# One-hot rows, copies and loop form of the tree stage in a language model tower

**Trace summary.** The page is one execution under the profiler, slowest core; times in us unless marked ns, Lnnn a source line. Parts: engine busy times, 40 slices in busy tenths (PEclk is TensorE's granted clock), DMA queues, the critical chain, the costliest instruction groups (busy, mean ns, idle before and its releaser), DMA issues.

```text
span 3673.7 us, 74030 instructions
## 1 busy us (share of the span) xinstructions
PE 3156.2 (86%) x21070; PEld 2275.9 (62%) x21419; DVE 3015.5 (82%) x15074; ACT 1909.5 (52%) x4232; POOL 2300.3 (63%) x2411
## 2 busy tenths in 40 slices
PE   5635999999999999999999999999999999999864
PEld 4523666666666666666666666666666666666643
DVE  5757889889888888898889988988888888987423
ACT  1002655655665655565556556655555565665510
POOL 1033776767676776777676777767776777777303
PEclk9998999999999999999999999999999999999855
DMA  4111444444444444444444444444444444444312
GB/s 122 43 29 46 146 128 127 127 129 130 128 129 126 136 127 130 129 130 130 125 127 127 133 126 130 131 125 132 129 131 129 129 128 126 131 131 137 106 24 39
DMA packets 250089, 430.36 MB, mean 117 GB/s; under 512 B 81977, under 2 KB 83172, under 8 KB 248992
## 3 DMA queue, kind: packets, MB, share of 16 engines
q1 hardware_dynamic: 181152, 289.10, 26.0%
q0 software_dynamic: 68608, 137.08, 14.0%
HBM read 421.15 MB, written 5.24 MB: 116 GB/s over the span
## 4 chain that ended last, share of the span: by engine, by line
DVE 56%; PE 27%; issue 7%; POOL 5%; ACT 4%; DMA 1%; DVEq 0%; SPq 0%; POOLq 0%; ACTq 0%
DVE early L965 10%; PE psD L1699 8%; PE psF L1691 5%; POOL mem L646 4%; ACT prob L1290 2%; DVE topi L926 2%; DVE topi L910 2%; DVE mem L945 2%; DVE prob L852 2%; PE psB L1498 2%; DVE mem L940 2%; DVE top L920 2%; PE psF L1693 2%; DVE sim L914 2%; DVE top L904 1%
## 5 line engine op out<-in xcount | busy, mean ns | idle before, releaser
L646 POOL DMA_INDIRECT mem<-in_kv_table,row_now x2048 | 2146.3, 1048 | 676.3 <-issue 598.8
L1699 PE MATMUL psD<-mem,weight 128*128 128x128 f32 x8192 | 1157.0, 286 | 18.5 <-ACT weight L1361 16.8
L1699 PEld LDWEIGHTS psD<-mem,weight 128*128 128x128 f32 x8192 | 1056.2, 197 | 163.7 <-issue 51.2
L1361 ACT ACTIVATE weight<-psF 128x512 f32<-128x512 f32 x1024 | 620.3, 606 | 877.9 <-PE psF L1693 874.5
L1691 PE MATMUL psF<-mem,pick 128*128 128x512 bf16 x2729 | 779.9, 387 | 20.7 <-ACT weight L1361 4.4
L965 DVE SCALAR_TENSOR_TENSOR early<-mem,w_now,early 128x128 f32<-128x128 f32 x1920 | 667.6, 348 | 46.4
L1693 PE MATMUL psF<-mem,forbid_b 128*128 128x512 bf16 x1021 | 392.6, 384 | 1.7
L1691 PEld LDWEIGHTS psF<-mem,pick 128*128 128x128 bf16 x3072 | 304.7, 100 | 140.5 <-issue 9.3
L1354 ACT ACTIVATE mem<-psA,lowest 128x512 bf16<-128x512 f32 x512 | 354.9, 693 | 2.9 <-PE psH L1682 2.2
L1354 ACT ACTIVATE mem<-psH,lowest 128x512 bf16<-128x512 f32 x512 | 351.4, 686 | 0.0
L614 POOL TENSOR_TENSOR tick_pool<-ones 128x1 f32<-128x1 f32 x188 | 45.0, 239 | 329.4 <-DVE row_now L1053 229.2
(11 more groups left out here) (389 smaller groups left out, 5378.1 us busy)
## 6 DMA issues: line engine op xcount, KB each, us to landing
mem<-in_kv_dense SPq DMA_DIRECT2D x1024, 256.0 KB
mem<-in_kv_table,row_now POOLq DMA_INDIRECT x2048
mem<-in_L_tok_leaf_ids SPq DMA_DIRECT2D x4, 2048.0 KB, 10.5
mem<-in_L_tok_op_ids SPq DMA_DIRECT2D x4, 896.0 KB, 9.6
slots_x<-hid SPq DMA_DIRECT2D x4, 320.0 KB, 4.2
ex_in<-slots_x SPq DMA_DIRECT2D x8, 160.0 KB, 2.8
slots_y<-mem SPq DMA_DIRECT2D x8, 160.0 KB, 2.2
mem<-in_L_ffn_w SPq DMA_DIRECT2D x16, 64.0 KB, 2.1
```

Source lines behind the costliest of these rows:

```text
L646: pool.indirect_dma_start(out=got[:, h, k, :], out_offset=None, in_=t["kv_table"], in_offset=bass.IndirectOffsetOnAxis(ap=row_now[:, q, c: ...
L1361: A.activation(weight[:, a % RING, :], score_banks[a % 2], ACT.Exp).then_inc(weighed, 1)
L1699: mm = T.matmul(psD[:, head(h)], weight[:, a % RING, head(h)], table[:, a % SLOTS_T, h, :], start=(a == 0 and h == 0), stop=(a == TILES - ...
```

**Old kernel.**

| what | value |
|---|---|
| median of three runs (lowest to highest) | 3674.01 us (3672.84 to 3678.53) |
| the profiled execution: its own time, its span | 3675.39 us, 3673.7 us |
| share of the span busy: PE, DVE, POOL, ACT | 86%, 82%, 63%, 52% |
| busy from 100 to 150 us: PE, DVE, ACT | 30.25, 36.56, 1.62 us, granted clock 1.00 |
| busy from 400 to 500 us: PE, DVE, ACT | 89.17, 80.97, 57.13 us, granted clock 0.95 |
| leaf ids, operation ids: issue to landing (median) | 10.5 us, 9.6 us |
| second load of leaf ids and of operation ids, issued at | 37.45 us, 38.33 us |
| VectorE leaf one-hot, 128x4096 from int32 | 3.9 us each, two a round |
| ScalarE fill of pick, 64x4096 to bf16 | 3.6 us each |
| leaf ids of round 0 compared by VectorE, start | 20.52 us |
| operation one-hot of round 0 on VectorE | from 28.67 us, 4.85 us |
| tables' first copy (L786) to the first leaf matmul | 33.52 us to 36.65 us |
| last VectorE chain of the kernel, 256 columns a step | 3667.18 us to 3671.2 us |

**Reference program.**

```python
h = _layer_norm(comp_emb[leaf_ids], gamma, beta)          # (2048, 8, 64)
off = 0
while h.shape[1] > 1:                                      # 4, 2, 1 nodes
    n = h.shape[1] // 2
    ops = op_emb[op_ids[:, off:off + n]]
    cat = jnp.concatenate([ops, h[:, 0::2], h[:, 1::2]], axis=-1)
    h = _layer_norm(jnp.einsum('nkc,cd->nkd', cat, W_bin) + b_bin, gamma, beta)
    off += n
root = h[:, 0]
out = root[struct_indices]                                 # zero where the index is 0 or 1
```

**Patch.** The operation one-hot rows move from VectorE to ScalarE (a square of the difference, then relu of one minus it), and each of the four rounds has rows of its own, in memory that later stages use. The leaf one-hot rows get a second buffer. The leaf level's sums are copied from PSUM to SBUF by ScalarE, and the normalisation reads the copy. The last step of a normalisation is now two operations over all nodes rather than one per node. The loops over rounds are written out, and TensorE's order becomes leaf level of round s, middle level of round s-1, top level of round s-2; the leaf level of round 1 also stands ahead of the folding of weights. The output's groups become four of eight tokens' blocks rather than eight of four.

```diff
 ETILES = CAP // P
-YGROUPS = 8
+YGROUPS = 4
 YB = NB // YGROUPS
...
         leaf_hot = lend(P, 2, NLEAF, SP, dt=BF16)
-        op_hot = lend(OPV, NOPS, SP, dt=BF16)
+        op_hot_first = lend(OPV, NOPS, SP, dt=BF16)
         roots = lend(P, NSTRUCT // P, D)
...
+        def borrowed(space, n):
+
+            flat = space if len(space.shape) == 2 else space.rearrange("p a b -> p (a b)")
+            return flat[:, 0:n * SP // 2].bitcast(BF16).rearrange("p (n t) -> p n t", n=n)
+
+        leaf_hot_parts = [[[leaf_hot[:, c, k * 4:k * 4 + 4, :] for k in range(2)] for c in range(2)],
+                          [[borrowed(x[:, :, :], 4) for x in pair] for pair in ((prob, probT), (kvT, prob1T))]]
+        op_hot_parts = [[op_hot_first], [borrowed(hid[0:OPV, 3 * SP // 2:], 5), borrowed(sim[0:OPV, :, :], 2)],
+                        [borrowed(weight[0:OPV, 2:4, :], 4), borrowed(qT[0:OPV, :, :], 2), borrowed(val[0:OPV, :], 1)],
+                        [borrowed(vo[0:OPV, :], 2), borrowed(q1T[0:OPV, :, :], 2), borrowed(ex[:, :, :], 2), borrowed(xT[0:OPV, :, :], 1)]]
+        raw = hot[:, 0:STILES * LEVELS[0] * D].rearrange("p (a d) -> p a d", d=D)
+
...
-        PK_BANKS = (psA, psD, psE, psB[:, 512:1024])
+        PK_BANKS = (psA, psD, psE, psH[:, 256:512])
         level_bank = (psB[:, 0:STILES * LEVELS[0] * D], psH[:, 0:STILES * LEVELS[1] * D], psD[:, 0:STILES * LEVELS[2] * D])
...
         leaf_ids_loaded, op_ids_loaded = sem("leaf_ids_loaded"), sem("op_ids_loaded")
-        leaf_hot_ready, op_hot_ready = sem("leaf_hot_ready"), sem("op_hot_ready")
+        leaf_hot_ready, op_hot_ready, raw_ready = sem("leaf_hot_ready"), sem("op_hot_ready"), sem("raw_ready")
         level_psum = [sem(f"level_psum{k}") for k in range(3)]
...
                 sp.dma_start(slots_x.rearrange("(a p r) d -> a p (r d)", a=4, p=P)[k], zeros).then_inc(zero_filled, 16)
-            with sp.Fori(1, SROUNDS) as s:
-                sp.wait_ge(leaf_hot_ready, s * 2)
+            for s in range(1, SROUNDS):
+                sp.wait_ge(leaf_hot_ready, s)
                 load_leaf_ids(s)
-                sp.wait_ge(op_hot_ready, s * 2)
+                sp.wait_ge(op_hot_ready, s * 2 - 1)
                 load_op_ids(s)
...
                 dve.wait_ge(leaf_ids_loaded, s * 16 + 16)
+                if s > 1:
+                    dve.wait_ge(level_psum[0], s - 1)
                 leaves = leaf_ids[:, :].rearrange("p (s n) -> p n s", n=NLEAF)
                 for c in range(2):
-                    V.tensor_scalar(leaf_hot[:, c, :, :], leaves, iota_part[:, c:c + 1], None, ALU.is_equal).then_inc(leaf_hot_ready, 1)
-
-            def op_one_hot(s, a, z):
-                dve.wait_ge(op_ids_loaded, s * 16 + 16)
-                V.tensor_scalar(op_hot[:, a:z, :], op_ids[:, :].rearrange("p (s n) -> p n s", n=NOPS)[:, a:z, :],
-                                iota_part[0:OPV, 0:1], None, ALU.is_equal).then_inc(op_hot_ready, 1)
-
+                    for k in range(2):
+                        i = V.tensor_scalar(leaf_hot_parts[s % 2][c][k], leaves[:, k * 4:k * 4 + 4, :], iota_part[:, c:c + 1], None, ALU.is_equal)
+                i.then_inc(leaf_hot_ready, 1)
...
             V.tensor_copy(opT[:, :], psA[0:D, 2 * P:2 * P + OPV]).then_inc(compT_ready, 1)
-            op_one_hot(0, 0, LEVELS[0])
-            op_one_hot(0, LEVELS[0], NOPS)
             dve.wait_ge(tab_psum, 1)
...
                 n = STILES * LEVELS[k]
-                src = level_bank[k].rearrange("p (a d) -> p a d", d=D)
-                dve.wait_ge(level_psum[k], s + 1)
-                tick(st)
+                if k == 0:
+                    dve.wait_ge(raw_ready, s + 1)
+                    src = raw
+                else:
+                    dve.wait_ge(level_psum[k], s + 1)
+                    src = level_bank[k].rearrange("p (a d) -> p a d", d=D)
+                run(moments(st, ln_struct, src, n))
+                mean, var, root = ln_struct[1], ln_struct[2], ln_struct[4][:, :].bitcast(F32)
+                st.seq(V.tensor_scalar(var[:, 0:n], mean[:, 0:n, 1], EPS, SHIFT, ALU.add, ALU.mult))
+                run(inverse_root(st, ln_struct, n))
                 if k < 2:
-                    run(norm(st, ln_struct, src, n, node[k][:, :, :], done=node_ready[k]))
+                    dst, done = node[k][:, :, :], node_ready[k]
+                    if s > 0:
+                        dve.wait_ge(nodeT_psum[k], s)
                 else:
-                    run(norm(st, ln_struct, src, n, roots[:, bass.ds(s * STILES, STILES), :], gamma, beta, roots_ready))
+                    dst, done = roots[:, s * STILES:(s + 1) * STILES, :], roots_ready
+                st.seq(V.tensor_tensor(dst, src, cast_cols(mean[:, 0:n, 0], D), ALU.subtract))
+                i = V.tensor_tensor(dst, dst, cast_cols(root[:, 0:n], D), ALU.mult)
+                if k < 2:
+                    i.then_inc(done, 1)
+                else:
+                    st.seq(i)
+                    run(affine(st, dst, n, gamma, beta, done))
                 st.restart()
-            def struct_round(s, more):
-
-                normalise_level(s, 1)
-                normalise_level(s + 1, 0)
-                if more:
+            leaf_one_hot(1)
+            for s in range(SROUNDS + 2):
+                if s < SROUNDS:
+                    normalise_level(s, 0)
+                if s + 2 < SROUNDS:
                     leaf_one_hot(s + 2)
-                dve.wait_ge(level_psum[2], s + 1)
-                op_one_hot(s + 1, LEVELS[0], NOPS)
-                normalise_level(s, 2)
-                if more:
-                    op_one_hot(s + 2, 0, LEVELS[0])
-
-            normalise_level(0, 0)
-            leaf_one_hot(1)
-            op_one_hot(1, 0, LEVELS[0])
-            with nc.Fori(0, SROUNDS - 2, engines=(mybir.EngineType.DVE,), hint_back_edge=True) as s:
-                struct_round(s, True)
-            struct_round(SROUNDS - 2, False)
-            normalise_level(SROUNDS - 1, 1)
-            normalise_level(SROUNDS - 1, 2)
+                if 0 < s <= SROUNDS:
+                    normalise_level(s - 1, 1)
+                if s > 1:
+                    normalise_level(s - 2, 2)
...
             A.activation(minus_b[:, :], ident[:, :], ACT.Copy, scale=-1.0).then_inc(by_mod_ready, 1)
+            def op_one_hot(s):
+
+                act.wait_ge(op_ids_loaded, s * 16 + 16)
+                ids = op_ids[:, :].rearrange("p (s n) -> p n s", n=NOPS)
+                a = 0
+                for part in op_hot_parts[s]:
+                    n = part.shape[1]
+                    i = A.activation(part, ids[:, a:a + n, :], ACT.Square, scale=-1.0, bias=iota_part[0:OPV, 0:1])
+                    a += n
+                i.then_inc(op_hot_ready, 1)
+                act.wait_ge(op_hot_ready, s * 2 + 1)
+                for part in op_hot_parts[s]:
+                    i = A.activation(part, part, ACT.Relu, scale=-1.0, bias=ones[0:OPV, 0:1])
+                i.then_inc(op_hot_ready, 1)
+
+            def copy_raw(s):
+                act.wait_ge(level_psum[0], s + 1)
+                if s > 0:
+                    act.wait_ge(node_ready[0], s)
+                copy(raw, level_bank[0].rearrange("p (a d) -> p a d", d=D), raw_ready)
+
+            op_one_hot(0)
+            op_one_hot(1)
+            copy_raw(0)
             act.wait_ge(wT_psum, 1)
...
                 A.activation(wT[:, a:z, :], bank[:, 0:(z - a) * D].rearrange("p (a d) -> p a d", d=D), ACT.Copy).then_inc(wT_ready, 1)
-            copy_nodeT(0, 0)
+            op_one_hot(2)
+            copy_raw(1)
             act.wait_ge(fold_psum, 1)
...
                 A.activation(wpk[:, :].rearrange("p (g c) -> p g c", g=4)[:, g], PK_BANKS[g][:, 0:2 * KEYS], ACT.Copy).then_inc(fold_ready, 1)
-            with nc.Fori(0, SROUNDS - 1, engines=(mybir.EngineType.Activation,), hint_back_edge=True) as s:
-                copy_nodeT(s, 1)
-                copy_nodeT(s + 1, 0)
-            copy_nodeT(SROUNDS - 1, 1)
+            copy_nodeT(0, 0)
+            op_one_hot(3)
+            for s in range(2, SROUNDS + 2):
+                if s < SROUNDS:
+                    copy_raw(s)
+                if s - 1 < SROUNDS:
+                    copy_nodeT(s - 1, 0)
+                copy_nodeT(s - 2, 1)
...
+            def op_rows(s, m, tile):
+                for part in op_hot_parts[s]:
+                    if m < part.shape[1]:
+                        return part[:, m, tile]
+                    m -= part.shape[1]
+
             def leaf_level(s):
-                pe.wait_ge(leaf_hot_ready, s * 2 + 2)
-                pe.wait_ge(op_hot_ready, s * 2 + 1)
+                pe.wait_ge(leaf_hot_ready, s + 1)
+                pe.wait_ge(op_hot_ready, s * 2 + 2)
+                if s > 0:
+                    pe.wait_ge(raw_ready, s)
                 for j in range(STILES):
...
                         for c in range(2):
```

(27 more changed lines are left out.)

**Estimate beforehand.** No engine is full in the tree, a chain of waits; after the change TensorE should set the pace. From 3674 us, 45 saved in the tree and 2 lost at the end give 3631, say 3632 us, within 3620 to 3646.

**Outcome.** Faster: a run takes 0.97% less time than it did.

| what | before | after |
|---|---|---|
| median (lowest to highest) | 3674.44 us (3672.84 to 3678.53, 4 runs) | 3637.85 us (3634.35 to 3648.18, 4 runs) |
| profiled execution: its own time, its span | 3675.39 us, 3673.7 us | 3638.49 us, 3636.7 us |
| store of the roots starts (end of the tree) | 225.88 us | 188.81 us |
| from there to the last store of slots_y (main loop, experts) | 3394.4 us | 3389.1 us |
| from there to the end (last gathers, output) | 53.5 us | 58.8 us |

The ratio is 0.9903, 95% interval 0.9882 to 0.9925: 36.6 us faster. In the two traces the 37.0 us of span are 37.1 gained in the tree, 5.3 gained in the middle stretch, whose code is unchanged, and 5.3 lost at the end. The middle stretch is between 3386 and 3400 us in the eight traces of this study, with no relation to the change, so its 5.3 us are taken for the difference between runs.

The account below looks back on a forecast made before the run.

Parts of the forecast that it names:

- The direction and the mechanism: Whole kernel: faster by over 0.2% (chance 0.95), because TensorE always has another round's level at hand in the tree.
- TensorE sets the pace at 32.5 us a round: Tree rounds: 16.5 us leaf, 10.4 middle and 5.6 top level on TensorE, 130 us for four rounds.
- The tree's sum: Tree: second leaf level ends 75, folding 4.5 us, matmuls 97, last normalisation 5.7; ends near 181 against 225.9, 45 us away.
- The start: Tree's start: first leaf level begins near 34.7 us; second ids land near 49, leaf rows follow, second leaf level near 58.5.
- The end of the tree: Last tree levels: TensorE's matmuls run to about 176 us, then the last normalisation, 5.7 us, ends near 181.
- The output groups: Kernel's end: last VectorE chain over 512 columns rather than 256, 4.0 us becoming about 6, 2 us come back.
- The way to a slower kernel: Tree's 12 level passes: written-out code costs 3.73 us each, 45 us back, 3676 us; held unlikely (within 0.2% 0.03, slower 0.02).

**Why the prediction held, and which of its steps missed.**

The forecast was 3632 us, made of 45 us taken from the tree and 2 us given back at the end; the kernel took 3637.85 us, 36.6 less than before. The direction and the mechanism held. The total is nearer than its terms, by luck: the tree gave 37.1 us, the end took 5.3, which makes 31.8, and the stretch between them, which the change does not touch, was 5.3 us shorter in the profiled run, by chance.

**The main cause.** Before, each round of the tree was a chain through one set of buffers: a leaf level, its normalisation on VectorE, the leaf comparisons, the operation rows, a reload of ids behind them, more operation rows, the next leaf level, 46.2 us a round in the later rounds. After, TensorE always has a level of another round to run and the rows are ready early, and a round is 31.95 us, which is the sum of its own work and two short copies that it waits for. Both the order and the rows of their own count. The changed kernel with the levels in the order of before stored the roots at 209.1 us, against 188.8 with the whole change and 225.9 before: 20.3 of the 37.1 us go with the order (6.7 of them for ScalarE's queue in that experiment rather than for the order itself, by an estimate), and 16.8 stay with the order of before. There a round without a hold-up was 36.2 us. So some 10 us of a round go with comparisons, rows and reload off the chain (19.7 us stood between a leaf level's normalisation and the next leaf level, then 10.3), and some 4 with the order, which also starts the second leaf level at 63.9 us and not at 79.2, ahead of the first middle level and the folding of weights. No run has the rows' own places or the second leaf buffer alone, so how the 10 us divide between them, and the small share of the normalisation's last step over all nodes, stays open.

**TensorE sets the pace at 32.5 us a round: right.** It was 31.95 us, with 9.9 us of waits in the 99 us from 90 to 189 us.

**The tree's sum.** Added without rounding, the forecast's own terms end the tree at 182.2 us and not near 181, 43.7 us earlier than before; the total is then 3632.3 us, so the forecast stands. The tree ended 6.6 us later than that. The late start below is 5.4 of them, the wait at the end 4.1, and 2.9 came back as the folding of weights (4.0 us for 4.5), the rounds and the last normalisation were shorter.

**The start: mis-sized.** The first leaf level was to begin near 34.7 us, freed of VectorE's operation rows. It began at 36.2, hardly before the 36.65 of the kernel before, as it now waited for ScalarE's two passes over the same ids (26.0 to 36.1 us). This cost nothing further, as TensorE was idle for 9.0 us before the second leaf level. That one was forecast to start at 58.5 us and started at 63.9. The second operation ids were to land near 49 us and landed at 52.3. ScalarE's two passes over 3584 elements were to take 7 us, worked out from a fill of 4096 float elements in 3.6 us; they took 10.5, of which the pass that reads int32 ids across a stride was 7.0 (1.96 ns an element) and the bf16 pass 3.5. With the rows made by VectorE in one comparison the level started at 62.4 us, 1.5 us earlier, of which 0.8 are ids that landed earlier in that run.

**The end of the tree: a wait was left out.** The forecast let TensorE run until the last normalisation. But all rounds' top levels share one PSUM bank, and the last one waited 4.1 us while VectorE still normalised the one before. With a second bank for every other round these matmuls followed their copy after 0.65 us instead of 4.11, and the roots were stored 4.8 us earlier, 3.5 of them the bank's.

**The output groups: 2 us forecast, 5.3 measured.** The forecast counted only the last VectorE chain, 4.0 us over 256 columns growing to about 6 over 512; it grew to 6.8. It left out that the 32 gathers ahead of it slow down beside VectorE's instructions over 512 columns (33.3 to 35.2 us busy, 2.1 us from the first start to the last), and a longer last store (2.5 to 3.0 us from the last sum to the end). With only the grouping changed in the kernel before, the stretch from the last expert's store to the end grew from 53.5 to 58.4 us. The Trainium skill, "SBUF — State Buffer", section "Who interferes with whom", states that VectorE in a two-port mode, which a tensor_scalar can enter, and GpSimd lock each other out of a shared pair of ports for a whole instruction. The trace bears on it only in part. Gathers that take 0.94 us alone took 1.34 to 1.40 us beside a memset, a tensor_scalar and a predicated copy, but the longest, 1.90 us, ran beside a memset, a comparison of two tensors and a predicated copy, with no tensor_scalar. Which of VectorE's instructions does it was not isolated.

**The way to a slower kernel rested on a misread row.** The forecast's strongest rival was that written-out code pays 3.73 us a level: the "issue" at 104.95 us in the chain of the kernel before was taken for what a loop edge costs. With the loops of the kernel before written out and nothing else changed, it was still there (3.79 us), and the kernel took 3675.5 us, ratio 1.0006 (0.999 to 1.0022). VectorE's timeline shows a leaf comparison running through it.

**Parts that hardly mattered.** Without ScalarE's copy of the leaf level's sums the second leaf level started 3.7 us later, 1.7 of them because ids landed later in that run, and the roots were stored 2.3 us later: later on, 15 us of middle and top level lie between two leaf levels and hide the normalisation. With the operation rows made by VectorE again the roots were stored 2.9 us earlier, of which 1.4 are faster matmuls by chance and 0.8 earlier ids, so the move to ScalarE brought nothing and cost less than one trace can show. Written out in the kernel before, the loops gave nothing.

**What to carry to other kernels.**

When rounds are independent and one engine waits for another's answer in each, let the first work on three rounds at once, and give every buffer and PSUM bank that the new order reaches across a second copy: the one left single is where the pipeline stops next. Look at what an "issue" in the chain covers in the engine's own timeline before giving it a cause. Fewer and larger groups at the end of a kernel lengthen the last group, which nothing hides, and should be priced by that. And before a difference of a few microseconds between two traces is given to the edit, look where in the chain it arises: here ids that landed earlier or later and a few faster matmuls made up most of two such differences.

**What was unexpected of the hardware.**

A ScalarE pass that reads int32 ids across a stride took 1.9 to 2.0 ns an element (6.76 us for 3584, 5.02 for 2560), a pass over contiguous bf16 0.92 (3.28 us for 3584). VectorE's comparison of such ids has two prices, which go with the number of id columns read (512 ids each). Over 2, 4 or 8 columns it took 1.0 to 1.1 ns an element (1.11 to 1.14 us for 1024, 2.07 for 2048, 3.92 for 4096). Over 3, 5 or 7 it took 1.8 to 1.9 (2.94 us for 1536, 4.81 for 2560, 6.60 for 3584). In each of these rows an odd number of columns costs nearly twice as much an element.

Three of the changed kernel's variants (rows by VectorE, no copy of the sums, a second bank) have a short stretch in which four pairs of float32 matmuls of 64 columns ran 0.56 us apart instead of 0.89, from 144.4, 117.7 and 145.8 us on. The chain with rows by VectorE, then the same place in the changed kernel:

```profile
144.41 0.43 PE psH L1575 x2
145.03 0.36 PE psH L1575 x2
```

```profile
145.97 0.69 PE psH L1581 x2
146.93 0.62 PE psH L1581 x2
```

Around it the recorded clock falls from 1.00 to 0.50, the lower of its two levels (with rows by VectorE 1.00 over 126 to 146 us, 0.64 over 146 to 148, 0.50 over 148 to 150), and stays there until at least 290 us, while the changed kernel's is 1.00 up to 300 us. TensorE had been at work in leaf and middle levels before, as it had in the changed kernel. The slower clock on record does not go with slower matmuls here: in the kernel without the copy the leaf levels before and behind the fall (from 98.25 us at 1.00, from 128.83 us at 0.50) both took 16.43 us. What causes the faster stretch is not shown.
